# Expert biases as three bf16 parts picked by a selector column, with the early tile map and the last group's statistics placed anew

## The diff under test

The biases are loaded into three copies, at partitions 0, 32 and 64, and split by GpSimd in step 8 of the first group into three bf16 parts that add up to the float32 value. A bias matmul takes as weights one column of a selector, broadcast to 128 columns, which has a one in the expert's row of each part. The zeroing and the placement are gone. The early map is made in step 7 of the last group and turned in step 8; the statistics of the last group's first half come behind the last step, those of its second half in the first pairs. The routing of the last group lies two pairs later than before.

```diff
-        two_rows = sb("two_rows", [P, P], FP32R)
-        b1_parts = edges_all
-        b2_parts = halves[:, 0, :, :].rearrange("p i n -> p (i n)")
+        bias_raw = sb("bias_raw", [3 * 32, F + D])
+        bias_bf = sb("bias_bf", [3 * 32, F + D], BF16)
+        pick = sb("pick", [3 * 32, E], BF16)
...
-        LAST_T, LAST_GATE, LAST_COUNT, LATE_MAP = {0: 0, 4: 1}, {1: 0, 5: 1}, {3: 0, 7: 1}, 11
+        EARLY_MAP, MAP_STEP, EARLY_TAKE = {(7, "a"): (0, 1), (7, "b"): (2, 3)}, 8, (8, "b")
+        LAST_T, LAST_GATE, LAST_COUNT, LATE_MAP = {2: 0, 6: 1}, {3: 0, 7: 1}, {5: 0, 9: 1}, 13
+        LAST_VECTOR = {-2: ["stats 1"], -1: ["moments 1"],
...
-        LAST_SEND = {2: (0, 0), 4: (0, 1), 7: (1, 0), 9: (1, 1)}
+        LAST_NORM, LAST_COPY, LAST_WEIGHT = {0: 0, 2: 1}, {2: 0, 6: 1}, {5: 0, 9: 1}
+        LAST_SEND = {4: (0, 0), 6: (0, 1), 9: (1, 0), 11: (1, 1)}
...
-        def place_biases(eng, parts, at, width):
-            eng.wait_ge(bias_zeroed, 2)
-            for part, row in ((bias_hi[:, :].bitcast(FP32), 0), (bias_lo[:, :], 32)):
-                eng.dma_start(parts[row:row + 1, :]..., part[:, at:at + width]).then_inc(bias_placed, 16)
...
+            def split_biases():
+                hi, mid, lo = (slice(part * 32, (part + 1) * 32) for part in range(3))
+                pool.wait_ge(loaded_bias, 6 * 16)
+                pool.tensor_copy(bias_bf[:, :], bias_raw[:, :]).then_inc(bias_split, 1)
+                pool.wait_ge(bias_split, 1)
+                for part in (mid, lo):
+                    pool.tensor_tensor(bias_raw[part, :], bias_raw[part, :], bias_bf[part, :], ALU.subtract).then_inc(bias_split, 1)
+                pool.wait_ge(bias_split, 3)
+                for part in (mid, lo):
+                    pool.tensor_copy(bias_bf[part, :], bias_raw[part, :]).then_inc(bias_split, 1)
+                pool.wait_ge(bias_split, 5)
+                pool.tensor_tensor(bias_raw[lo, :], bias_raw[lo, :], bias_bf[lo, :], ALU.subtract).then_inc(bias_split, 1)
+                pool.wait_ge(bias_split, 6)
+                pool.tensor_copy(bias_bf[lo, :], bias_raw[lo, :]).then_inc(bias_split, 1)
...
-            pool.memset(b1_parts[:, :].bitcast(FP32), 0.0).then_inc(bias_zeroed, 1)
-            pool.memset(b2_parts.bitcast(FP32), 0.0).then_inc(bias_zeroed, 1)
...
-            pe.wait_ge(bias_placed, 4 * 16)
+            pe.wait_ge(bias_split, 7)
+            pe.wait_ge(pick_ready, 3)
...
-                        pe.matmul(o, lhsT=two_rows[:, :], rhs=b1_parts[:, bass.ds(e_up[j] * F, F)], start=True, stop=False)
+                        pe.matmul(o, lhsT=pick[:, bass.ds(e_up[j], 1)].to_broadcast([3 * 32, P]), rhs=bias_bf[:, 0:F], start=True, stop=False)
...
+                    if p == 3:
+                        pe.wait_ge(x1_ready, G * S)
...
-                        pe.matmul(o[:, 0:D], lhsT=two_rows[:, :], rhs=b2_parts[:, bass.ds(e_down[j] * D, D)], start=True, stop=False, skip_group_check=True)
+                        pe.matmul(o[:, 0:D], lhsT=pick[:, bass.ds(e_down[j], 1)].to_broadcast([3 * 32, P]), rhs=bias_bf[:, F:F + D], start=True, stop=False, skip_group_check=True)
...
             groups(v, step)
-            post_x1(G - 1, S - 1)
-            post_stats(G - 1, S - 1)
-            post_moments(G - 1, S - 1)
+            post_stats(G - 1, 0)
+            post_x1(G - 1, 1)
+            post_moments(G - 1, 0)
```

More of the change, by code:

```diff
@@ L145, in build @@
         pad_rows = sb("pad_rows", [1, E], I32)
-        bias_raw = sb("bias_raw", [E, F + D])
-        bias_hi = sb("bias_hi", [E, F + D], FP32R)
-        bias_lo = bias_raw
-        two_rows = sb("two_rows", [P, P], FP32R)
-        b1_parts = edges_all
-        b2_parts = halves[:, 0, :, :].rearrange("p i n -> p (i n)")
-        assert E * F == S * C * N and E * D == 4 * N
+        assert E <= 32
+        bias_raw = sb("bias_raw", [3 * 32, F + D])
+        bias_bf = sb("bias_bf", [3 * 32, F + D], BF16)
+        pick = sb("pick", [3 * 32, E], BF16)
         room = [adj_raw[q][:, 1:4, :].rearrange("p c n -> p (c n)") for q in range(2)]
@@ L216, in build @@
         loaded_bias = sem("loaded_bias")
-        bias_split_hi, bias_split = sem("bias_split_hi"), sem("bias_split")
-        bias_zeroed, bias_placed = sem("bias_zeroed"), sem("bias_placed")
+        bias_split, pick_ready = sem("bias_split"), sem("pick_ready")
         mapping, mapped, map_done, map_ready = sem("mapping"), sem("mapped"), sem("map_done"), sem("map_ready")
@@ L262, in build @@
         MAP_PARTS = 4
-        LAST_T, LAST_GATE, LAST_COUNT, LATE_MAP = {0: 0, 4: 1}, {1: 0, 5: 1}, {3: 0, 7: 1}, 11
[L267 to L270, removed]
-        LAST_SEND = {2: (0, 0), 4: (0, 1), 7: (1, 0), 9: (1, 1)}
-        assert LATE_MAP < SLOTS
+        EARLY_MAP, MAP_STEP, EARLY_TAKE = {(7, "a"): (0, 1), (7, "b"): (2, 3)}, 8, (8, "b")
+        LAST_T, LAST_GATE, LAST_COUNT, LATE_MAP = {2: 0, 6: 1}, {3: 0, 7: 1}, {5: 0, 9: 1}, 13
+        LAST_VECTOR = {-2: ["stats 1"], -1: ["moments 1"],
+                       3: ["logits 0"], 4: ["chosen 0"], 5: ["places 0", "slots 0"],
+                       7: ["logits 1"], 8: ["chosen 1"], 9: ["places 1", "slots 1", "ends"],
+                       10: ["map 0"], 11: ["map 1"], 12: ["map 2", "map 3"], 13: ["map"]}
+        LAST_NORM, LAST_COPY, LAST_WEIGHT = {0: 0, 2: 1}, {2: 0, 6: 1}, {5: 0, 9: 1}
+        LAST_SEND = {4: (0, 0), 6: (0, 1), 9: (1, 0), 11: (1, 1)}
+        assert 2 * (LATE_MAP + 4) < EARLY
         def w_piece(i):
@@ L322, in batches @@
                 unit(b)
-        def place_biases(eng, parts, at, width):
-            eng.wait_ge(bias_zeroed, 2)
-            for part, row in ((bias_hi[:, :].bitcast(FP32), 0), (bias_lo[:, :], 32)):
-                eng.dma_start(parts[row:row + 1, :].bitcast(FP32).rearrange("o (e f) -> o e f", e=E), part[:, at:at + width]).then_inc(bias_placed, 16)
         @block.sync
@@ L344, in _ @@
             sp.dma_start(gate_w_sb[:, :], gate_w).then_inc(loaded_consts, 16)
-            sp.dma_start(bias_raw[:, 0:F], b1).then_inc(loaded_bias, 16)
-            sp.dma_start(bias_raw[:, F:F + D], b2).then_inc(loaded_bias, 16)
             sp.wait_ge(consts_set, CONSTS)
+            for part in range(3):
+                for dst, src in ((bias_raw[part * 32:part * 32 + E, 0:F], b1), (bias_raw[part * 32:part * 32 + E, F:F + D], b2)):
+                    sp.dma_start(dst, src).then_inc(loaded_bias, 16)
             sp.dma_start(dispatched[E * REGION:E * REGION + P, :], pad[:, :]).then_inc(padded, 16)
@@ L359, in _, with pad_region @@
                     sp.dma_start(adj_raw[s][:, :, :], adj[bass.ds(g * S + s, 1), :, :].rearrange("b (c p) j -> p (b c) j", p=P)).then_inc(loaded_adj[s], 16)
-            def pad_regions(first):
-                for row in map_values(sp, pad_rows[0:1, first:first + 2], E * REGION - P):
-                    sp.dma_start(dispatched[bass.ds(row, P), :], pad[:, :]).then_inc(padded, 16)
+            def pad_region(e):
+                row, = map_values(sp, pad_rows[0:1, e:e + 1], E * REGION - P)
+                sp.dma_start(dispatched[bass.ds(row, P), :], pad[:, :]).then_inc(padded, 16)
             def load_slots(i, reused):
                 for u in range(SLOTS):
-                    if not reused and u == 2:
-                        place_biases(sp, b2_parts, F, D)
                     if not reused and u == SLOTS - 2:
@@ L375, in load_slots @@
                         sp.dma_start(slot[u][:, j, :], dispatched[bass.ds(row, P), :]).then_inc(slot_loaded[u], 16)
-                    if i == 1 and u >= SLOTS - E // 2:
-                        if u == SLOTS - E // 2:
+                    if i in (2, 3) and u >= SLOTS - E // 2:
+                        if i == 2 and u == SLOTS - E // 2:
                             sp.wait_ge(map_ready, 2)
-                        pad_regions(2 * (u - (SLOTS - E // 2)))
+                        pad_region((i - 2) * (E // 2) + u - (SLOTS - E // 2))
             sp.wait_ge(map_ready, 1)
@@ L438, in _ @@
             pool.memset(pad[:, D + 1:D + 2].bitcast(I32), SKIP).then_inc(consts_set, 1)
[L439 to L442, removed]
+            pool.memset(pick[:, :], 0.0).then_inc(consts_set, 1)
+            pool.memset(bias_raw[:, :], 0.0).then_inc(consts_set, 1)
             pool.wait_ge(consts_set, CONSTS)
@@ L495, in step, with set_pick @@
                 if first and k == LOADS:
[L496 to L499, removed]
+                    split_biases()
+                if first and k == LOADS + 1:
+                    set_pick()
+            def split_biases():
[12 more added lines that the diff above has]
+                pool.tensor_copy(bias_bf[lo, :], bias_raw[lo, :]).then_inc(bias_split, 1)
+                pool.wait_ge(bias_split, 7)
+            def set_pick():
+                for part in range(3):
+                    if part:
+                        pool.wait_ge(pick_ready, part)
```

(34 more changed lines are left out.)

## The computation

```python
x = x + gnn(layernorm(x), adj, nodemask)          # 16 graphs of 512 nodes, width 128
x = x + ffn(layernorm(x), ...)

def gnn(x, ...):                                  # 5 layers
    for l in range(5):
        m = h @ weight[l]
        agg = einsum('bij,bid->bjd', A, m)        # A = (adj != 0)
        h = gru_cell(agg, h, w_ih, w_hh, b_ih, b_hh)

def ffn(x, ...):                                  # 16 experts, 2 of them for each node
    topk_vals, topk_idx = top_k(x @ gate_w + gate_b, 2)
    topk_w = softmax(topk_vals)
    h = relu(einsum('bsh,ehf->bsef', x, w1) + b1)           # b1: 16 x 256
    expert_out = einsum('bsef,efh->bseh', h, w2) + b2       # b2: 16 x 128
    y = x + sum over the 2 of topk_w * expert_out
    return layernorm(y) * gamma + beta
```

## The kernel as it stood

| what | value |
|---|---|
| time, median of 3 runs | 902.85 us (901.8 to 904.93) |
| profiled execution | 902.54 us, span 900.4 us |
| busy, TensorE (PE) | 822.0 us, 91% |
| busy, its weight loads (PEld) | 675.3 us, 75% |
| busy, VectorE (DVE) | 743.9 us, 83% |
| busy, ScalarE (ACT) | 546.7 us, 61% |
| busy, GpSimd (POOL) | 502.5 us, 56% |

### One profiled run, no edit

How to read it: one execution, slowest core, us unless ns; L and a number is a source line. 1 busy time by engine, 2 the same in 40 slices (tenths; PEclk the granted TensorE clock), 3 DMA queues, 4 the chain that set the end, 5 groups by cost and what they waited for, 6 DMA issues and landing times.

```text
span 900.4 us, 15988 instructions
## 1 busy us (share of the span) xinstructions
PE 822.0 (91%) x4642; PEld 675.3 (75%) x4642; DVE 743.9 (83%) x2309; ACT 546.7 (61%) x1096; POOL 502.5 (56%) x498
## 2 busy tenths in 40 slices
PE   6988999999999999999999999949979999995873
PEld 4666787787788787788778778739979999995321
DVE  5889989899899898988988988976856777774697
ACT  5666676685675676676677566635434544454584
POOL 3355327435535643723832742753777777676596
PEclk9999999999999999999999999979998999998897
DMA  9414201300300200210210100112344333320873
GB/s 299 118 53 144 86 1 34 109 1 28 115 0 22 96 26 13 83 48 7 86 50 2 39 10 1 33 45 76 90 110 113 108 108 104 89 68 23 233 218 105
DMA packets 77214, 67.39 MB, mean 75 GB/s; under 512 B 8834, under 2 KB 63022, under 8 KB 77133
## 3 DMA queue, kind: packets, MB, share of 16 engines
q1 hardware_dynamic: 68272, 49.39, 19.4%
q0 software_dynamic: 8704, 16.93, 5.3%
q10 hardware_dynamic: 156, 0.07, 0.0%
HBM read 44.07 MB, written 23.28 MB: 75 GB/s over the span
## 4 chain that ended last, share of the span: by engine, by line
PE 47%; POOL 19%; DVE 14%; issue 10%; SPq 3%; ACT 3%; DMA 2%; POOLq 0%; ACTq 0%; DVEq 0%
POOL dispatched L471 12%; PE bank L551 6%; PE bank L553 5%; PE bank L552 5%; POOL halves L455 5%; PE bank L770 4%; PE bank L578 4%; PE bank L581 3%; PE bank L734 3%; DVE d_sb L1153 2%; PE bank L722 2%; DVE norm L1257 2%; PE bank L598 2%; SPq L344 2%; PE bank L742 2%
## 5 line engine op out<-in xcount | busy, mean ns | idle before, releaser
L455 POOL TENSOR_TENSOR halves<-h,halves 128x512 fp32r<-128x512 f32 x80 | 103.4, 1292 | 245.3 <-ACT halves L794 244.9
L471 POOL DMA_INDIRECT dispatched<-payload,slots x128 | 135.9, 1062 | 35.0 <-issue 34.7
L846 ACT ACTIVATE r_sb<-bank,bias_rz 128x512 f32<-128x512 f32 x80 | 54.8, 684 | 131.7 <-PE bank L553 131.7
L902 ACT ACTIVATE adj_raw<-bank 128x512 f32<-128x512 f32 x72 | 43.0, 597 | 106.2 <-PE bank L725 103.4
L551 PE MATMUL bank<-halves,w_hh_hi 128*128 128x512 f32 x240 | 95.6, 398 | 9.6 <-POOL halves L455 9.6
L794 ACT ACTIVATE halves<-bank 128x256 fp32r<-128x256 f32 (+1 forms) x188 | 93.0, 516 | 8.6 <-PE bank L742 7.5
L553 PE MATMUL bank<-halves,w_hh_hi 128*128 128x512 f32 x240 | 95.0, 396 | 0.0
L552 PE MATMUL bank<-halves,w_hh_lo 128*128 128x512 f32 x240 | 94.8, 395 | 0.0
L578 PE MATMUL bank<-edges_all,halves 128*128 128x512 f32 x320 | 89.7, 402 | 0.0
L862 ACT ACTIVATE n_sb<-t_sb,cols 128x256 f32<-128x256 f32 x160 | 72.6, 502 | 24.9 <-DVE t_sb L1148 24.3
L581 PE MATMUL bank<-edges_all,halves 128*128 128x512 f32 x320 | 87.1, 394 | 0.2 <-DVE halves L1143 0.2
(11 more groups left out here) (211 smaller groups left out, 2420.4 us busy)
## 6 DMA issues: line engine op xcount, KB each, us to landing
adj_raw<-in_adj SPq DMA_DIRECT2D x16, 1024.0 KB, 5.2
edges_all<-result SPq DMA_DIRECT2D x32, 256.0 KB, 3.3
adj_raw<-dispatched SPq DMA_DIRECT2D x120, 65.0 KB, 2.0
payload<-in_L_ffn_w SPq DMA_DIRECT2D x8, 512.0 KB, 4.0
out_x<-adj_raw SPq DMA_DIRECT2D x16, 256.0 KB, 2.2
dispatched<-payload,slots POOLq DMA_INDIRECT x128, 2.4
h<-dispatched SPq DMA_DIRECT2D x24, 65.0 KB, 2.0
dispatched<-pad SPq DMA_DIRECT2D x17, 65.0 KB
```

Source lines behind the costliest of these rows:

```text
L455: pool.tensor_tensor(h_lo[s], h[s][:, :], h_hi[s].bitcast(FP32), ALU.subtract).then_inc(h_lo_ready, 1)
L471: pool.indirect_dma_start(out=dispatched[:, :], out_offset=bass.IndirectOffsetOnAxis(ap=slots[s][:, c * K + k:c * K + k + 1], axis=0), in_ ...
```

## Measured

The changed kernel took 894.46 us (median of 4 runs, 893.01 to 895.47) against 903.44 us before (4 runs, 901.8 to 904.93): a ratio of 0.99, 95% interval 0.9876 to 0.9923, 9.0 us less. The profiled execution took 895.47 us with a span of 893.1 us. TensorE is busy for 819.1 us (92%) and its weight loads for 665.9 us (75%).

The account below looks back on a forecast made before the run. TensorE's weight loads were taken to bound the pairs, then GpSimd's sends after about 5 us gained. The sum 902.85 - 5 (hand-over) - 5 (pairs) + 1 (first group) was given as 893.5 us, range 888 to 900.

Parts of the forecast that it names:

- the hand-over: From GNN groups to expert pairs: without the bias placement and with an earlier map, pairs start near 597 us; 5 us gained.
- the bf16 bias matmuls were the gain: Rival tested with the bias change alone: the bias part is all of the gain, 893.5 to 896.5 us; no chance given.
- all three terms of its sum: 5 us gained at the hand-over, 5 us gained in the pairs, 1 us lost in the first group.
- delay for making the map in fewer steps: Last GNN group: the map's small VectorE chains sit in two steps instead of four, costing 1 to 2 us.
- The pairs: 72 expert pairs: cheaper bias loads save 0.15 to 0.2 us a pair, not all kept; about 5 us gained.
- weight loads set the pace: TensorE in the pairs: 24 loads at about 0.114 us give the 2.75 us a pair takes.
- GpSimd's sends: In the pairs: two sends a pair take 2.54 us, with the last group's 16 making 203 us, then the bound.
- The first group: Group 0: seven bias operations of about 1 us in one step where GpSimd's low part is due; 1 us lost.

## Looking back

### Why the prediction was nearly right

The time fell by 9.0 us (903.44 to 894.46), and 893.5 us had been forecast. The main cause is the hand-over. The stretch from the start of the last transposes of h to that of the first tile's, in which TensorE had stood still for 8.27 us, shrank from 8.95 to 0.80 us, and that took both halves of the change: with the bias part alone it was 4.97 us, since TensorE then waited for the first tile, whose load waits for the map; with the schedule alone it was 5.25 us, since TensorE then waited for the biases to be placed. With the bias part alone the kernel took 900.43 us, and with the schedule alone 899.24 us, against 903.37 us before. That the bf16 bias matmuls were the gain is ruled out by the first of these runs. The forecast was right in the hand-over as its mechanism and in the total, and wrong in the size of all three terms of its sum; that the errors cancelled to within 1 us is luck. Its own terms, 902.85 - 5 - 5 + 1, add up to 893.85 us.

**The hand-over was forecast at 5 us, with 1 to 2 us of delay for making the map in fewer steps in it; it gave more.** The delay was 1.5 us, and the stretch gave back 8.15 us: 6.65 together. The way from the first tile to the first result got another 1.91 us shorter, which the forecast did not have. It is the schedule's doing: with the schedule alone this stretch was 13.41 us, before it was 15.74, and with the bias part alone 16.45. The timelines show how (start us, us, engine, line, instruction, idle before and releaser), before:

```profile
614.48 0.22 PE L771 MATMUL bank<-w_parts,halves 128*128 x1
...
617.34 0.60 DVE L1227 TENSOR_SCALAR r_sb<-bank,adj_raw 128x128 f32<-128x128 f32 x2
```

and after:

```profile
610.95 0.22 PE L783 MATMUL bank<-w_parts,halves 128*128 x1
...
611.21 0.61 DVE L1238 TENSOR_SCALAR r_sb<-bank,adj_raw 128x128 f32<-128x128 f32 x2 [0.66 <-PE bank L783]
```

Before, TensorE was done with the first results at 614.70 us, and VectorE came to them 2.64 us later, behind the gating of the last group's first half (615.81 to 617.43). After, VectorE waits for them. The gating isn't gone: it now lies behind the first result, from 614.48 us on, so part of the 1.91 us is only moved into the next stretch.

**The pairs were forecast to gain 5 us, 0.15 to 0.2 us each, because weight loads set the pace; that step failed.** The loads did halve (192 to 99 ns), but a pair went from 2.75 to 2.72 us; from first to last result 2.4 us were gained, and 1.9 us with the bias part alone. The timelines show why. TensorE around one up matmul of before, whose weights are fp32 (start us, us, engine, line, instruction):

```profile
726.35 0.28 PE L725 MATMUL bank<-w_hi,halves 128*128 x1
...
726.47 0.28 PE L722 MATMUL bank<-edges_all,two_rows 128*128 x1
...
726.59 0.28 PE L723 MATMUL bank<-w_hi,halves 128*128 x1
...
726.70 0.28 PE L724 MATMUL bank<-w_lo,halves 128*128 x1
...
726.82 0.28 PE L725 MATMUL bank<-w_hi,halves 128*128 x1
```

and the same five matmuls after:

```profile
751.62 0.28 PE L735 MATMUL bank<-w_hi,halves 128*128 x1
...
751.74 0.28 PE L732 MATMUL bank<-bias_bf,pick 96*128 96x256 bf16 x1
...
751.78 0.37 PE L733 MATMUL bank<-w_hi,halves 128*128 x1
...
751.98 0.28 PE L734 MATMUL bank<-w_lo,halves 128*128 x1
...
752.10 0.28 PE L735 MATMUL bank<-w_hi,halves 128*128 x1
```

The matmul behind the bias starts 0.04 us after it instead of 0.12, but the one behind that comes 0.20 us later instead of 0.11: from first to last it is 0.48 us after and 0.47 before. Four matmuls of 256 columns take this long whichever load is short, which I read as the columns setting the pace here and the load being hidden. Around a down bias of 128 columns a little is left. The starts from the last down matmul of one tile (line 771, now 783) to the next one of that line, before:

```profile
725.31 0.22 PE L771 MATMUL bank<-w_parts,agg_lo 128*128 x1
...
725.65 0.22 PE L771 MATMUL bank<-w_parts,agg_lo 128*128 x1
```

and after:

```profile
750.66 0.22 PE L783 MATMUL bank<-w_parts,agg_lo 128*128 x1
...
750.97 0.22 PE L783 MATMUL bank<-w_parts,agg_lo 128*128 x1
```

That is 0.34 us before and 0.31 after. A pair has two such places, and the quickest pairs did become 0.07 us shorter (2.67 against 2.74); others after are longer, two of them 3.1 us, so that the mean is 2.72. What lengthens those stays open. The Trainium skill, "TensorE: Matmul & The Clock Gate", section "Weight-path perf modes — Fast Weight Load (FWL) and DoubleRow", gives about a factor of two for loading weights that aren't fp32; the 99 against 192 ns agree. The same page, section "Back-to-back issue gap", says that in a stream of loads and matmuls the spacing is set by both, and gives 262 cycles at 2.4 GHz for a single matmul of 256 columns taken by itself, an estimate of 0.109 us; the 0.11 to 0.12 us between the matmuls of before lie close to it, at a granted clock of 1.00 of full speed there.

TensorE's clock may have a part in the 2.4 us too. Around 674.6 us, at the end of a wait for the load of a tile (3.80 us before, 2.25 us after), the granted clock fell to 0.50 of full speed, which is 1.2 GHz, and it stayed there for some 6.8 us before and 3.4 us after. With the bias part alone it was 6.8 us as well, so the 1.9 us gained there owe nothing to it. At the hand-over the clock is not the gain: it fell to 0.50 behind TensorE's waits in both, at about 596.0 us before and 599.6 us after, and from the first tile on it was low for about 6.2 us before and 6.8 us after.

**GpSimd's sends were forecast to bound the pairs; TensorE still did, but by less than 1 us.** The busy times of the changed kernel in a stretch of the pairs (stretch, us, and then busy us and count of PE, PEld, DVE, ACT and POOL, granted clock, DMA share, GB/s):

```profile
720.00:805.00 85.00, 85.00 (x758) 83.14 (x756) 64.29 (x189) 43.43 (x96) 64.74 (x67) 1.00 0.36 99
```

TensorE has no gap. At 2.72 us a pair it stays above the 2.54 us that two sends take. But GpSimd also has the 16 sends of the last group, and runs behind for most of the pairs. From 624.49 us on no send waits longer than the 0.3 us of its issue, until this one, with six more sends behind it (start us, us, engine, line, instruction, idle before and releaser):

```profile
810.79 0.97 POOL L536 DMA_INDIRECT result<-xfT,adj_raw  x1 [0.30 <-issue]
812.88 0.97 POOL L536 DMA_INDIRECT result<-xfT,adj_raw  x1 [1.12 <-issue]
```

Before, GpSimd had caught up at 764 us. So of the 207.39 us from the first to the last result after, all but 4.4 us are sends and their issue; the forecast had 203 us and no waits. Behind the first pairs, where 3.6 of the 4.4 us lie, quicker pairs could have taken only the 0.8 us of this last wait, by an estimate from these rows; with the split spread over four steps there was no such wait left.

**The first group was forecast to lose 1 us; the trace shows 2.4 us.** The split held GpSimd's low part up by 1.1 us, as thought. What was overlooked is the other 1.3 us: six bias loads stand ahead of the constants in the queue, and VectorE's wait for beta grew from 0.75 to 2.82 us. With the loads moved behind the constants and the split spread over four steps both delays went away in the trace, but the spreading brought another of 1.5 us, and the time, 893.51 us, can't be told from 894.46. Whether the 2.4 us reach the end stays open.

The last stage was 1.2 us longer in the profiled execution after, and 1.4 to 2.1 us longer than before in those of the other three kernels that were run. In these traces the granted clock stays at 0.50 until about 9.3 us behind the last send before, and 11.2 us after; that this is the cause is not shown.

### What to carry to other kernels

A standstill between two stages often has several waits behind each other: count what releases the next one once the last is gone, since here either half of the change alone took 4 us from a stretch of 9 and both took 8. A faster weight load is worth only what the matmul beside it does not hide, so look at the distance over a few matmuls, not at the mean of the load; and look at the next bound, which here was GpSimd's queue, less than 1 us away. Work that is moved into an early, seemingly idle stage can be paid for in its queues: small loads ahead of a constant held the first group up by 1.3 us here, and the arithmetic by 1.1 us.

### What the runs showed of the hardware

A VectorE operation on 16 elements a partition took 1.72 us while GpSimd's zeroing ran beside it. From the timeline of before:

```profile
594.76 1.81 POOL L515 MEMSET halves<- 128x2048 f32 x1
594.89 1.72 DVE L1081 TENSOR_SCALAR count_f<-count_f 128x16 f32<-128x16 f32 x1
596.64 0.17 DVE L1082 TENSOR_SCALAR count_f<-count_f 128x16 f32<-128x16 f32 x1
```

It ends when the memset ends (596.61 and 596.57 us), and its twin behind it takes 0.17 us. In the changed kernel, where nothing is zeroed there, it takes 0.17 us too:

```profile
593.17 0.17 DVE L1091 TENSOR_SCALAR count_f<-count_f 128x16 f32<-128x16 f32 x1
```

So the zeroing did not only stand ahead of the placement: it held up the map, and with it the tile loads, by some 1.5 us. With the bias part alone, where nothing is zeroed either, the copying of the map begins 0.93 us behind the start of the last transposes of h, and before the change 2.48 us behind it. The Trainium skill, "SBUF — State Buffer", section "Who interferes with whom", says that such VectorE operations can take a port pair that they share with GpSimd, and that whoever comes second waits for the whole instruction; this pair of rows agrees.
